# A four-layer kernel on one core: first trip's transfers and norm moved, decay mixed first, and a new merge of its two stages

## The chip, the cores and the metric

The kernel runs on one core of a Trainium2 chip. The metric is the device time of one execution in microseconds, the median of several runs. TensorE is called PE here, VectorE DVE, ScalarE ACT, GpSimd POOL and SyncE SP.

## What is computed

Eight batch elements of 128 x 256 go through four layers, each of which also reads a context `ctx` of the same shape:

```python
# layer 0: non-local block, without softmax
y = (theta(x)^T @ phi(ctx) / 256) @ g(ctx);  x = batchnorm(w(y)) + x
# layer 1: 16 heads of width 8, softmax over 256 keys, mean and std of the values
mean, ex2 = attn @ v, attn @ (v * v);  std = sqrt(relu(ex2 - mean * mean))
x = (masked_instance_norm(x) * std + mean) * mask
# layer 2: self attention, cross attention (16 heads of width 16), feed forward with gelu, each behind a layernorm
# layer 3: a recurrent block behind a layernorm
sx = shift(xa) - xa
xxx = tanh((xa + sx * maa_x) @ maa_w1)              # five parts of 32
xm = xa + sx * (maa_stack + xxx @ maa_w2)           # five mixes: k, w (decay), v, r, g
w = exp(-exp(time_decay + tanh(xw @ td_w1) @ td_w2))
out_t = r_t @ (u * k_t v_t + s);  s = k_t v_t + w_t * s
x1 = x + (groupnorm(out) * silu(xg @ Wg)) @ Wo
x = x1 + sigmoid(xr2 @ Wfr) * (relu(xk2 @ Wfk)^2 @ Wfv)
```

## The kernel before

**Trips and stages.** The eight elements are worked on in pairs, four trips. A trip has two stages: A is layers 0 and 1, B is layers 2 and 3. `trips` (L384) issues stage A of trip 0 alone ("first A"), then three times stage A of trip i merged with stage B of trip i-1, and last stage B of trip 3 alone ("last B"). PSUM is divided: `PA` (four banks) belongs to A, `PB` (four banks) to B.

**The merge.** Each engine's stage is a generator that yields the name of a phase before the code of that phase. `PHASES_A` and `PHASES_B` (L304 to L328) are the phases of a stage in order, and `AMONG` (L332) says how many A phases follow which B phase. `walk` (L376) takes each engine's generators through that one order. Every engine executes its own instructions strictly in the order written; semaphores tie the engines together.

**Stage A.** `pg` to `q` are the products of layer 0 and the projections of layer 1. The keys (`split(1)`) and queries (`split(0)`) are split into three bf16 parts each, written to DRAM and read back stacked (`sp_stage_a`, L394: five key writes, three key reads of 384 KB, six query writes of 64 KB, six query reads of 192 KB). `("s", b, h)`: two score matmuls for head h of element b (L1161) and the DVE maximum (L754). `("max", b)`: the maxima are transposed, split in three and sent through DRAM into the query stack. `norm` and `unit` (L766 to L785): the instance norm's moments on DVE, one square root on ACT (L560), the normalised input. `("t", b, h)`: two matmuls of shifted scores (L1187), the exponential on ACT (L566), and after each group of four heads 16 matmuls with the values (L1201). The first of them waits (L1178 to L1181) for the maxima's parts of both elements and for the squared values. `("o", b, q)`, `var`, `x2`: output transposes, standard deviation, layer output.

**Stage B.** `ATTENTION` (L311) lists four attentions u = 0 to 3 (self for two elements, cross for two): `score` (16 matmuls, L1303; DVE scales and masks four heads at a time, L876; POOL adds the fill for forbidden places, L476), `max` (L884), `exp` (ACT, L608), `turn` (transposes, L1318, and copies), `ctx` (L1332), `tail`, `res`; `norm`, `hat`, `query` make the cross queries. Then come the feed forward (`ff`, L1370; `ff2`, L1259) and layer 3. For layer 3, `tx` (L1381) gives the tanh input, `("mix", f)` is two PE products, two DVE operations (L971) and one POOL addition (L487) for each of the five mixes in the order k, w, v, r, g. `td1`, `td2` make the decay from mix w (L1401, L1409; ACT L649 to L656), `v3`, `k3`, `r3` project mixes v, k, r (L1245). `ruk` is r * u * k on DVE (L983). The four `("spread", e, half)` are eight matmuls each (L1428) that spread V over PB's banks; DVE multiplies them by K (L997) and runs four scans (L1002); POOL multiplies the states by R (L493). `sum`, `g3`, `sum1` (L1438, L1245, L1448) add them up, and `centre`, `gvar`, `og`, `wo`, a layernorm, `xk`, `fr`, `fv` finish the layer. The last tanh (L685) needs ACT's table for tanh.

**Fillers.** `warmed` (L1081) wraps PE's two stages. Ahead of the code of a phase, its waits too, it issues as many bf16 matmuls of 128 x 256 on the identity (L1088) as the table `WARM` gives for that phase. Their result is used by nobody. There are four tables: "first A", "A" (trips 1 to 3), "B" (trips 0 to 2) and "last B". For "first A" they go to `PB` and are always issued. For the other three they go where `spare[0]` points, and where it is `None` none is issued: that is from phase `k` to `("s", 0, 0)`, from `("max", 0)` to `("s", 1, 3)` and from `("max", 1)` to `x2` of the stage A that is merged with them. In last B, `spare[0]` always points somewhere, so each of its numbers counts.

Of the kernel before, what the change touches and what calls it, by code (L numbers as in the profile page):

```python
# [15 lines left out]
ALU = mybir.AluOpType  # L16
# [46 lines left out]
CHAIN = {"dve_a": 32, "dve_b": 25, "act_b": 3}  # L63


def four_layers(nc, x, ctxt, kv_mask, self_mask, cross_mask, cols, rows, wa, ww_t, theta_w, wh, wo, w_ff1, w_ff2,
                w3, maa_w1, maa_w2, td_w1, td_w2, sel, gather, out):
    with ExitStack() as stack:
# [128 lines left out]
        XMX = [XM4[:, f] for f in range(NF - 1)] + [XI]  # L197
# [55 lines left out]
        sc_mm, sc_masked, sc_filled = sem("sc_mm", 8), sem("sc_masked", 16), sem("sc_filled", 16)  # L253
# [53 lines left out]
        for b in range(PAIR):  # L307
# [18 lines left out]
        PHASES_B += ["td1", "v3", "td2", "k3", "r3", "ruk"]  # L326
        PHASES_B += [("spread", e, half) for e in range(2) for half in range(2)]
# [4 lines left out]
        AMONG = ((2, ('ln', 0)), (1, ('hat', 0)), (2, ('score', 0, 0)), (1, ('max', 0, 0)), (2, ('exp', 1, 3)),  # L332
                 (3, ('sums', 1)), (1, ('turn', 1, 3)), (1, ('ctx', 1, 0)), (1, ('ctx', 1, 1)), (1, ('hat', 1, 1)),
                 (4, ('max', 2, 1)), (1, ('move', 2)), (1, ('exp', 2, 2)), (1, ('score', 3, 0)), (1, ('max', 3, 0)),
                 (3, ('exp', 3, 0)), (2, ('turn', 3, 1)), (1, ('sums', 3)), (1, ('turn', 3, 3)), (2, ('ctx', 3, 0)),
                 (1, ('ln', 2)), (3, ('hat', 2)), (3, ('ff', 0)), (1, ('ff', 2)), (3, ('ff', 3)), (1, ('ln', 3)),
                 (4, ('hat', 3)), (3, 'tx'), (1, ('mix', 0)), (2, ('mix', 1)), (2, ('mix', 2)), (1, ('mix', 3)),
                 (4, ('mix', 4)), (2, 'td1'), (1, 'v3'), (2, 'k3'), (2, 'ruk'), (2, ('spread', 0, 1)),
                 (4, ('spread', 1, 0)), (3, ('spread', 1, 1)), (1, 'sum'), (2, 'g3'), (4, 'bonus'), (1, 'centre'),
                 (2, 'og'), (1, 'wo'))  # L340

        def order():

            left, after = list(PHASES_A), {}
            for n, phase in AMONG:
# [5 lines left out]
        WARM = {"first A": {'pg': 20, 'mt': 1, 'bt': 2, 'q': 6, ('s', 0, 0): 24, ('s', 0, 3): 1, ('s', 0, 5): 1,  # L351
# [5 lines left out]
                "last B": {('hat', 0): 24, ('q', 0): 5, ('score', 1, 0): 2, ('move', 0): 1, ('turn', 0, 1): 3,  # L357
                        ('turn', 0, 3): 7, ('ctx', 0, 1): 6, ('tail', 0): 1, ('hat', 1, 0): 8,
                        ('sums', 1): 2, ('turn', 1, 3): 2, ('tail', 1): 2, ('hat', 1, 1): 12,
                        ('score', 3, 0): 3, ('turn', 2, 2): 2, ('ctx', 2, 1): 6, ('turn', 3, 2): 7,  # L360
                        ('turn', 3, 3): 4, ('tail', 3): 2, ('hat', 2): 16, ('ff', 0): 4, 'ff2': 5,
                        ('hat', 3): 18, 'tx': 13, ('mix', 0): 3, 'v3': 1, ('spread', 0, 0): 3,
# [31 lines left out]
        def sp_stage_a(sp, it):  # L394
# [19 lines left out]
            sp.wait_ge(k_out, due(k_out, it, K_SLOTS * 16))  # L414
            for i in range(NSPLIT):
                sp.dma_start(KS[NSPLIT * D1 * i:NSPLIT * D1 * (i + 1), :, :],
                             k_dram[i:i + NSPLIT].rearrange("s d h n -> (s d) h n")).then_inc(stack_in, 16)
# [290 lines left out]
        def dve_stage_a(dve, it):  # L708
# [73 lines left out]
            for b in range(PAIR):  # L782
                last = v.tensor_scalar(XN[:, b, :], X1[:, b, :], IST[:, 4, b:b + 1], IST[:, 7, b:b + 1], ALU.subtract, ALU.mult)
# [756 lines left out]
```

## Time and profile before

| | |
|---|---|
| Median of 3 runs | 826.32 us (825.03 to 836.0) |
| The profiled execution | 828.23 us |
| Its span, first to last instruction | 826.1 us |
| PE busy | 666.4 us, 81% |
| DVE busy | 540.4 us, 65% |
| ACT busy | 352.7 us, 43% |
| POOL busy | 166.7 us, 20% |
| Mean granted clock of PE | 0.933 of full |

First A fills the span up to about 108 us, the three merged trips take about 184 us each, and last B runs from about 668 us to the end. Busy time says how long an engine had an instruction in it. For PE it includes the time in which a matmul drains while the next could already enter.

### The profile page before, as it was taken

What the parts mean: (1) busy time and instruction counts of PE and PEld (TensorE: products, weight loads), DVE (VectorE), ACT (ScalarE), POOL (GpSimd) and SP (SyncE); (2) the same over time, 40 slices, a digit from 0 to 9 for tenths busy, and PEclk for the clock granted to TensorE, in tenths of its full rate; (3) what the DMA queues carried; (4) which work ended last, traced back from release to release, by engine and by line L of the source; (5) the groups of instructions that cost most, each with busy time, mean ns of one, the idle gap of its engine ahead of it and who ended that gap; (6) DMA issues with size and microseconds to landing.
All of it is one profiled execution on the core that took longest, in us unless ns stands there. A gap on an engine that the chain in (4) does not pass through costs nothing.

```text
span 826.1 us, 11976 instructions
## 1 busy us (share of the span) xinstructions
PE 666.4 (81%) x4568; PEld 479.1 (58%) x4568; DVE 540.4 (65%) x1122; ACT 352.7 (43%) x955; POOL 166.7 (20%) x148
## 2 busy tenths in 40 slices
PE   6297777878899688878899688778899688887796
PEld 4133456656567466656567466556566476665575
DVE  4194358887549668897549668987549647834554
ACT  1004527444544246554634247454543247651113
POOL 5000005320033105220024005320114014501210
PEclk9757989989899899999999899999999899999989
DMA  2682016000000106000000115000000000000000
GB/s 63 155 339 77 1 55 136 7 3 1 4 1 1 35 28 136 21 3 2 2 1 8 29 47 135 1 3 3 1 1 8 1 13 1 2 1 1 0 1 13
DMA packets 15769, 27.69 MB, mean 34 GB/s; under 512 B 2893, under 2 KB 13693, under 8 KB 14333
## 3 DMA queue, kind: packets, MB, share of 16 engines
q1 hardware_dynamic: 11360, 16.80, 8.6%
q10 hardware_dynamic: 3648, 9.55, 3.2%
q0 software_dynamic: 704, 0.59, 0.3%
q8 instruction: 36, 0.59, 0.3%
q14 instruction: 21, 0.16, 0.1%
HBM read 21.41 MB, written 5.51 MB: 33 GB/s over the span
## 4 chain that ended last, share of the span: by engine, by line
PE 54%; DVE 30%; ACT 7%; issue 3%; DMA 3%; POOL 2%; SPq 1%; ACTq 0%; DVEq 0%
PE PB L1245 6%; PE PB L1259 5%; DVE MX L754 4%; PE PB L1370 3%; DVE AREA_B L1002 3%; PE PA L1201 3%; PE PB L1303 3%; PE PA L1088 3%; PE PB L1332 3%; PE PA L1187 2%; PE PB L1318 2%; PE PB L1340 2%; PE PB L1438 2%; DVE AREA_C L876 2%; PE PB L1448 2%
## 5 line engine op out<-in xcount | busy, mean ns | idle before, releaser
L566 ACT ACTIVATE AREA_A<-PA 128x512 f32<-128x512 f32 x128 | 70.9, 595 | 56.4 <-PE PA L1187 56.1
L754 DVE TENSOR_REDUCE MX<-PA 128x2 f32<-128x512 f32 x128 | 80.9, 680 | 20.1 <-PE PA L1161 19.5
L1088 PE MATMUL PA<-ident 128*128 128x256 bf16 x499 | 76.1, 291 | 13.5 <-DVE X L812 8.9
L1161 PE MATMUL PA<-KS,QS 96*128 96x256 bf16 x256 | 52.7, 321 | 22.9 <-DMA QS<-q_parts 15.2
L1088 PEld LDWEIGHTS PA<-ident 128*128 128x128 bf16 x499 | 49.8, 104 | 29.6 <-DVE X L812 9.9
L608 ACT ACTIVATE AREA_B<-AREA_B,NMX 128x128 f32<-128x128 f32 x128 | 49.5, 390 | 13.6 <-DVE NMX L884 13.6
L487 POOL TENSOR_TENSOR AREA_B<-AREA_B,LNT 128x512 f32<-128x512 f32 x16 | 20.2, 1269 | 171.4 <-DVE AREA_B L971 171.1
L1187 PE MATMUL PA<-QS,KS 128*128 128x256 bf16 x256 | 46.7, 294 | 8.5 <-ACT AREA_A L566 6.6
L608 ACT ACTIVATE AREA_C<-AREA_C,NMX 128x128 f32<-128x128 f32 x128 | 49.5, 390 | 4.3 <-DVE NMX L884 3.4
L1002 DVE TENSOR_TENSOR_SCAN AREA_B<-WS,AREA_B 128x256 f32<-128x256 f32 x64 | 51.0, 855 | 0.5
L1161 PEld LDWEIGHTS PA<-KS,QS 96*128 96x128 bf16 x256 | 23.0, 106 | 43.0 <-DVE MX L754 22.3
L493 POOL TENSOR_TENSOR AREA_B<-AREA_B,R 128x1024 f32<-128x1024 f32 x12 | 28.3, 2356 | 80.2 <-DVE AREA_B L1002 80.2
L1187 PEld LDWEIGHTS PA<-QS,KS 128*128 128x128 bf16 x256 | 21.1, 101 | 35.1 <-ACT AREA_A L566 23.8
L793 DVE COPY OT<-PA 128x256 f32<-128x256 f32 x32 | 13.2, 420 | 42.5 <-PE PA L1201 42.5
L467 POOL MEMSET AREA_B<- 128x1024 f32 x4 | 3.8, 951 | 173.4 <-DVE X L812 87.5
L1303 PE MATMUL PB<-AREA_B 32*128 32x128 f32 x512 | 36.9, 283 | 0.5 <-DVE AREA_B L876 0.2
L1303 PEld LDWEIGHTS PB<-AREA_B 32*128 32x128 f32 x512 | 31.1, 186 | 9.7 <-issue 9.1
L1201 PE MATMUL PA<-AREA_A,VV 128*32 128x256 f32 x512 | 34.6, 391 | 0.0
L1428 PE MATMUL PB<-AREA_C,SEL 128*128 128x256 f32 x128 | 29.8, 382 | 3.4 <-ACT R L665 1.9
L1370 PE MATMUL PB<-LNT,W 128*128 128x256 f32 x128 | 29.6, 381 | 0.8 <-DVE LNT L838 0.4
L476 POOL TENSOR_TENSOR AREA_B<-AREA_B,SFILL 128x512 f32<-128x512 f32 x16 | 19.9, 1267 | 50.8 <-DVE AREA_B L876 50.8
L1318 PE MATMUL PB<-ident,AREA_B 128*128 128x128 f32 x128 | 20.8, 287 | 11.6 <-DVE AREA_B L888 6.0
(270 smaller groups left out, 1510.4 us busy)
## 6 DMA issues: line engine op xcount, KB each, us to landing
KS<-k_parts SPq DMA_DIRECT2D x12, 384.0 KB
QS<-q_parts SPq DMA_DIRECT2D x24, 192.0 KB
k_parts<-AREA_A SPq DMA_DIRECT2D x20, 128.0 KB, 2.4
W<-in_w_ff_dram ACTq DMA_DIRECT2D x2, 1024.0 KB, 11.6
W<-in_w_dram ACTq DMA_DIRECT2D x1, 2048.0 KB, 16.9
q_parts<-AREA_A SPq DMA_DIRECT2D x24, 64.0 KB, 2.1
WH<-in_wh_dram ACTq DMA_DIRECT2D x1, 1536.0 KB, 6.4
CTX<-in_ctxt_dram SPq DMA_DIRECT2D x4, 256.0 KB, 2.8
```

The source lines that it names most:

```text
L566: nc.scalar.activation(PT[:, u % (2 * G), :, :], PA[:, u % 2, :], ACT.Exp).then_inc(t_exp, 1)
L608: last = nc.scalar.activation(SM[u % 2][:, h, :], SM[u % 2][:, h, :], ACT.Exp, bias=NMX2[u % 2][:, h:h + 1], accum_out=RS2[u % 2][:, n:n + 1])
L754: v.tensor_reduce(MX[:, b, :, h], PA[:, u % 3, :].rearrange("p (q k) -> p q k", q=2), AX.X, ALU.max).then_inc(s_max, 1)
L1002: last = v.tensor_tensor_scan(ST3[:, e, j, :], WS[:, e, :, :].rearrange("p b t -> p (b t)"), KV3[:, j, :, :].rearrange("p b t -> p (b t)") ...
L1088: nc.tensor.matmul(to, pattern[:, 0:128], pattern, start=True, stop=True)
L1161: last = mm(PA[:, u % 3, q * N:(q + 1) * N], QS[0:K_SCORES, b, h, q * 128:(q + 1) * 128], KS[0:K_SCORES, h, b * N:(b + 1) * N], start=True ...
L1187: last = mm(PA[:, u % 2, k * N:(k + 1) * N], KS[:, h, o:o + 128], QS[:, b, h, :], start=True, stop=True)
L1201: last = mm(PA[32 * g:32 * g + 32, 2 + t % 2, 0:N], VV[:, 2 * b + k, VC * hh:VC * hh + 32], PT[:, (b * H1 + hh) % (2 * G), k, :], start=(k ...
L1245: last = mm(PB[:, bank, e * T:(e + 1) * T], w(c, e), src(c), start=(c == 0), stop=(c == 1))
L1259: last = mm(PB[:, bank + b, 0:N], src(c, b), w(c), start=(c == 0), stop=(c == n - 1))
L1303: last = mm(PB[:, bank + k, t * C:(t + 1) * C], QT[32 * g:32 * g + 32, t, b * C:(b + 1) * C], KT[a][32 * g:32 * g + 32, t // 2, b * C:(b + ...
L1370: last = mm(PB[:, o // 2, (o % 2) * T:(o % 2 + 1) * T], W1[:, c, o * P:(o + 1) * P], LNT[:, c, :], start=(c == 0), stop=(c == 1))
```

## The change

1. **First trip, transfers.** The three key reads of trip 0 are issued behind the first element's three query writes, instead of ahead of all six. Later trips are as before.
2. **First trip, norm.** In trip 0 the moments, the square root and the unit step stand in phase `q`, behind the query split, instead of behind the second maximum.
3. **A wait moved.** The waits for both elements' maxima parts and for the squared values move from the first shifted-score matmul to the first value matmul.
4. **Mixes.** They are made in the order w, v, k, r, g. `td1`, `v3` and `k3` follow in that order, the first two spreads stand ahead of `r3`, and `ruk` stands between the scans of e = 0 and e = 1. Mix r gets a buffer of its own.
5. **Fill.** For u = 3 POOL fills only the first four heads of each half of the scores, and DVE fills the other four.
6. **Table.** At `xk` ACT takes a tanh of one column, so that the table is there ahead of the last tanh.
7. **Merge.** `AMONG` and all four tables of `WARM` are new.

```diff
-CHAIN = {"dve_a": 32, "dve_b": 25, "act_b": 3}
+CHAIN = {"dve_a": 32, "dve_b": 27, "act_b": 3}
...
+        FILLED = {(u, g): 4 * u + g + 1 if u < 3 else 13 + g // 2 for u in range(4) for g in range(4)}
+        MIXES = (1, 2, 0, 3, 4)
+        XMX = [XM4[:, f] for f in range(3)] + [AREA_B[:, 4096:4608].rearrange("p (e n) -> p e n", e=2), XI]
...
-        PHASES_B += ["td1", "v3", "td2", "k3", "r3", "ruk"]
-        PHASES_B += [("spread", e, half) for e in range(2) for half in range(2)]
+        PHASES_B += ["td1", "v3", "td2", "k3", ("spread", 0, 0), ("spread", 0, 1), "r3", "ruk", ("spread", 1, 0), ("spread", 1, 1)]
...
                 for part in range(NSPLIT):
                     sp.dma_start(q_dram[b, part].rearrange("d h n -> h d n"),
                                  QKP[:, 0, part, b * N:(b + 1) * N]).then_inc(q_out[b], 16)
+                if it == 0 and b == 0:
+                    read_keys()
...
+            if it == 0:
+                act.wait_ge(ivar_ready, due(ivar_ready, it, 1))
+                nc.scalar.activation(IST[:, 6, :], IST[:, 5, :], ACT.Sqrt).then_inc(istd_ready, 1)
             yield ("s", 0, 0)
...
             yield "xk"
+            nc.scalar.activation(cell_act[:, :], eps[:, :], ACT.Tanh)
...
             split(0).then_inc(qp_ready, 1)
+            if it == 0:
+                moments()
+                unit()
...
+                        if u == 3 and k:
+                            dve.wait_ge(sc_masked, due(sc_masked, it, 4 * u + g + 1))
+                            step(v.tensor_tensor(SM[u % 2][:, 4 * g:4 * g + 4, :], SM[u % 2][:, 4 * g:4 * g + 4, :],
+                                                 CFILL[:, u % 2, :].unsqueeze(1).to_broadcast([P, 4, C]), ALU.add))
...
                     if h == 0:
                         pe.wait_ge(maxp_in[b], due(maxp_in[b], it, 16))
-                        if b == 0:
-                            pe.wait_ge(m_parts, due(m_parts, it, PAIR))
-                            pe.wait_ge(vsq_ready, due(vsq_ready, it, 1))
...
+                if e:
+                    yield "r3"
+                    pe.wait_ge(mix_ready, due(mix_ready, it, 4))
+                    pe.wait_ge(kv_ready, due(kv_ready, it, 1))
+                    project(0, lambda c, n: W3[:, c, 0, n * P:(n + 1) * P], lambda c: XMX[3][:, c, :]).then_inc(r3_mm, 1)
...
+                    if (e, half) == (0, 0):
                         pe.wait_ge(v3_ready, due(v3_ready, it, 1))
+                        pe.wait_ge(w_ready, due(w_ready, it, 1))
+                        pe.wait_ge(mix_used, due(mix_used, it, 5))
+                    if (e, half) == (0, 1):
                         pe.wait_ge(k3_ready, due(k3_ready, it, 1))
...
-                "last B": {('hat', 0): 24, ('q', 0): 5, ('score', 1, 0): 2, ('move', 0): 1, ('turn', 0, 1): 3,
...
+                "last B": {('ln', 0): 7, ('hat', 0): 20, ('q', 0): 3, ('max', 0, 0): 9, ('score', 1, 0): 3, ('exp', 0, 1): 1,
+                        ('move', 0): 18, ('exp', 0, 2): 1, ('exp', 0, 3): 20, ('max', 0, 1): 10,
...
+                        ('exp', 1, 1): 10, ('turn', 1, 0): 1, ('tail', 0): 1, ('move', 1): 20,
+                        ('exp', 1, 2): 21, ('res', 0): 22, ('norm', 0): 18, ('turn', 1, 1): 6,
...
+                "B": {('ln', 0): 14, ('hat', 0): 3, ('q', 0): 22, ('kv', 0): 12, ('score', 0, 0): 17, ('score', 0, 1): 6,
...
+                        ('turn', 1, 3): 2, ('ctx', 1, 0): 1, ('tail', 1): 7, ('max', 2, 0): 8,
+                        ('exp', 2, 0): 20, ('res', 1): 23, ('norm', 1): 6, ('score', 2, 1): 7,
```

Many numbers of the new tables stand at phases where `spare[0]` is `None`, or that PE doesn't have. Counted in the two orders phase by phase, with `spare[0]` as it stands at each, these are the fillers that are really issued:

| Fillers issued | before | after |
|---|---|---|
| first A, up to `("s", 0, 0)` | 53 | 54 |
| first A, scores and maxima (`("s", 0, 1)` to `("max", 1)`) | 14 | 127 |
| first A, `("t", 0, 0)` to `x2` | 58 | 196 |
| a stage A of trips 1 to 3 | 15 | 67 |
| a stage B of trips 0 to 2 | 66 | 210 |
| both of these, between the first score and the second maximum | 46 | 244 |
| last B, `("hat", 0)` | 24 | 20 |
| last B, `("q", 0)` to `("res", 3)` | 75 | 556 |
| last B, `("hat", 2)` to the end | 157 | 133 |
| the whole program | 624 | 1917 |

In last B the largest blocks ahead of one working phase are 87 ahead of `("turn", 1, 1)`, 44 ahead of `("hat", 2)`, 40 ahead of `("kv", 1)`, 38 ahead of `("hat", 1, 1)` and 37 ahead of `("turn", 3, 1)`. In a merged trip it is 57 ahead of `("s", 0, 10)`. At `g3` of last B 24 fillers become 1.

## Rows read from the trace of the kernel before

**Rows 1.** The chain that ended last, share of the span by engine.
```profile
PE 54%; DVE 30%; ACT 7%; issue 3%; DMA 3%; POOL 2%; SPq 1%; ACTq 0%; DVEq 0%
```
**Rows 2.** By stretch: length, busy us of PE, PEld, DVE, ACT, POOL; granted clock; DMA.
```profile
41.00:63.00 22.00, 20.60 (x80) 7.19 (x77) 20.90 (x37) 0.00 (x0) 0.00 (x0) 0.50 0.87 336
72.00:108.00 36.00, 26.22 (x242) 13.37 (x242) 9.90 (x26) 19.17 (x34) 0.00 (x0) 0.95 0.00 1
668.00:733.00 65.00, 57.11 (x521) 44.55 (x520) 45.36 (x97) 40.41 (x159) 21.77 (x21) 1.00 0.02 5
336.00:392.00 56.00, 45.31 (x385) 34.65 (x383) 48.76 (x98) 26.64 (x98) 10.74 (x10) 0.97 0.01 2
...
29.60:67.10 37.50, 24.49 (x97) 9.70 (x98) 24.12 (x44) 0.00 (x0) 0.00 (x0) 0.50 0.84 274
```
**Rows 3.** The fillers' line: count, ns min/median/max, first and last start.
```profile
L1088 PE MATMUL PA<-ident x499: 270/273/421, 108.4 to 815.7; 128*128 128x256 bf16 x167
...
L1088 PE MATMUL PB<-ident x125: 272/273/421, 6.7 to 102.6; 128*128 128x256 bf16 x125
```
**Rows 4.** Timeline at `g3`: start, length, engine, line, operation [idle before].
```profile
792.11 2.78 PE L1088 MATMUL PA<-ident 128*128 128x256 bf16 x24
...
794.73 1.89 PE L1245 MATMUL PB<-XI,W 128*128 128x256 f32 x8
```
**Rows 5.** PE's groups in 668 to 733: busy, mean ns | idle before.
```profile
L1088 PE MATMUL PA<-ident 128*128 128x256 bf16 x110 | 15.2, 273 | 0.0
```
**Rows 6.** Timeline of the first trip's transfers.
```profile
25.09 1.12 SPq L416 DMA_DIRECT2D KS<-k_parts  x3
...
26.25 3.75 SPq L422 DMA_DIRECT2D q_parts<-AREA_A  x6
35.03 2.33 SPq L427 DMA_DIRECT2D QS<-q_parts  x6
...
40.66 1.44 PE L1161 MATMUL PA<-KS,QS 96*128 96x256 bf16 x6 [15.22 <-DMA QS<-q_parts]
41.28 4.28 DVE L754 TENSOR_REDUCE MX<-PA 128x2 f32<-128x512 f32 x7 [15.36 <-PE PA L1161]
```
**Rows 7.** Timeline from the first trip's norm to its first exponentials.
```profile
63.19 0.60 PE L1170 MATMUL PA<-ident,MX 128*16 128x128 f32 x2 [0.33 <-DVE MX L754]
...
70.09 0.20 ACT L560 ACTIVATE IST<-IST 128x2 f32<-128x2 f32 x1 [46.54 <-DVE IST L778]
...
71.29 0.69 DVE L785 TENSOR_TENSOR X<-X,MF 128x512 f32<-128x512 f32 x1
71.60 2.82 ACT L566 ACTIVATE AREA_A<-PA 128x512 f32<-128x512 f32 x5
```
**Rows 8.** Timeline of layer 3 in last B, mixes to first scan.
```profile
760.00 4.93 POOL L487 TENSOR_TENSOR AREA_B<-AREA_B,LNT 128x512 f32<-128x512 f32 x4 [37.68 <-DVE AREA_B L971]
...
762.55 1.13 PE L1401 MATMUL PB<-AREA_B,TW 128*64 128x256 f32 x4 [1.44 <-POOL AREA_B L487]
...
768.26 3.72 PE L1245 MATMUL PB<-AREA_B,W 128*128 128x256 f32 x16
...
772.70 0.88 DVE L983 SCALAR_TENSOR_TENSOR AREA_C<-R,col,AREA_C 128x256 f32<-128x256 f32 x2 [4.70 <-ACT R L665]
772.87 5.42 PE L1428 MATMUL PB<-AREA_C,SEL 128*128 128x256 f32 x24 [0.56 <-ACT R L665]
...
774.87 1.22 DVE L997 TENSOR_TENSOR AREA_B<-PB,AREA_C 128x1016 f32<-128x1016 f32 x1 [1.20 <-PE PB L1428]
```
**Rows 9.** The chain in last B at the fourth attention's fill: start, us, what.
```profile
715.32 2.51 POOL AREA_C L476 x2
```
**Rows 10.** Timeline of the last tanh.
```profile
819.90 1.28 ACT L685 ACT_TABLE_LOAD   x1
...
821.19 0.60 ACT L685 ACTIVATE R<-PB 128x512 f32<-128x512 f32 x1
821.82 0.42 DVE L1048 SCALAR_TENSOR_TENSOR R<-R,PB 128x256 f32<-128x256 f32 x1 [4.49 <-ACT R L685]
```

More of the change, by code:

```diff
@@ new lines, in four_layers @@
+        AMONG = ((2, ('ln', 0)), (1, ('hat', 0)), (2, ('score', 0, 0)), (1, ('max', 0, 0)), (3, ('exp', 1, 3)),
+                 (2, ('query', 0)), (1, ('sums', 1)), (4, ('ctx', 1, 0)), (3, ('norm', 1)), (1, ('exp', 2, 1)),
+                 (1, ('max', 2, 1)), (1, ('exp', 2, 2)), (1, ('score', 3, 0)), (1, ('sums', 2)), (2, ('ctx', 2, 1)),
+                 (1, ('move', 3)), (1, ('exp', 3, 3)), (1, ('turn', 3, 2)), (3, ('turn', 3, 3)), (1, ('ln', 2)),
+                 (3, ('hat', 2)), (2, ('ff', 0)), (1, ('ff', 1)), (1, ('ff', 2)), (3, ('ff', 3)), (5, ('ln', 3)),
+                 (1, ('hat', 3)), (4, 'xi'), (1, 'tx'), (2, ('mix', 0)), (3, ('mix', 1)), (3, ('mix', 2)), (1, 'td1'),
+                 (3, 'v3'), (2, 'td2'), (1, 'k3'), (2, ('spread', 0, 0)), (3, ('spread', 0, 1)), (2, 'r3'),
+                 (1, ('spread', 1, 0)), (2, ('spread', 1, 1)), (5, 'bonus'), (1, 'centre'), (1, 'gvar'), (1, 'og'),
+                 (1, ('ln', 4)))
@@ L413, in sp_stage_a, with read_keys @@
             sp.dma_start(KS[ROW_MASK:ROW_MASK + 1, :, :], mask_dram.rearrange("(o h) n -> o h n", o=1)).then_inc(stack_in, 16)
[L414 to L417, printed above, removed]
+            def read_keys():
+                sp.wait_ge(k_out, due(k_out, it, K_SLOTS * 16))
+                for i in range(NSPLIT):
+                    sp.dma_start(KS[NSPLIT * D1 * i:NSPLIT * D1 * (i + 1), :, :],
+                                 k_dram[i:i + NSPLIT].rearrange("s d h n -> (s d) h n")).then_inc(stack_in, 16)
+            if it:
+                read_keys()
             yield "q"
@@ L483, in pool_stage_b @@
                     nc.gpsimd.tensor_tensor(RSD[:, b:b + 1], VEP[:, b:b + 1], minus_half[:, :], ALU.pow).then_inc(ln_rsd, 1)
-            for f in range(NF):
-                yield ("mix", f)
-                pool.wait_ge(mix_used, due(mix_used, it, f + 1))
+            for n, f in enumerate(MIXES):
+                yield ("mix", n)
+                pool.wait_ge(mix_used, due(mix_used, it, n + 1))
                 nc.gpsimd.tensor_tensor(XMX[f][:, :, :], XMX[f][:, :, :], LNT[:, :, :], ALU.add).then_inc(mix_ready, 1)
@@ L766, in dve_stage_a @@
             yield "norm"
[L767 to L785 removed]
+            if it:
+                moments()
+            yield "unit"
+            if it:
+                unit()
             for b in range(PAIR):
@@ L966, in dve_stage_b @@
             last.then_inc(xi_ready, 1)
-            for f in range(NF):
-                yield ("mix", f)
-                dve.wait_ge(mix_mm, due(mix_mm, it, f + 1))
+            for n, f in enumerate(MIXES):
+                yield ("mix", n)
+                dve.wait_ge(mix_mm, due(mix_mm, it, n + 1))
                 for e in range(2):
-                    last = v.scalar_tensor_tensor(out=XMX[f][:, e, :], in0=PB[:, f % 4, e * T:(e + 1) * T],
+                    last = v.scalar_tensor_tensor(out=XMX[f][:, e, :], in0=PB[:, n % 4, e * T:(e + 1) * T],
                                                   scalar=cv("stack", 2 * f + e), in1=SX[:, e, :], op0=ALU.add, op1=ALU.mult)
@@ L1384, in pe_stage_b @@
             last.then_inc(tx_mm, 1)
-            for f in range(4):
-                yield ("mix", f)
-                if f == 0:
+            for n, f in enumerate(MIXES[:4]):
+                yield ("mix", n)
+                if n == 0:
                     pe.wait_ge(tx_ready, due(tx_ready, it, 1))
                 for e in range(2):
-                    last = mm(PB[:, f, e * T:(e + 1) * T], MW2[DM * f:DM * f + DM, e * P:(e + 1) * P], TX[DM * f:DM * f + DM, :],
+                    last = mm(PB[:, n, e * T:(e + 1) * T], MW2[DM * f:DM * f + DM, e * P:(e + 1) * P], TX[DM * f:DM * f + DM, :],
                               start=True, stop=True)
@@ L1439, in pe_stage_b @@
             yield "g3"
+            pe.wait_ge(mix_ready, due(mix_ready, it, 5))
             pe.wait_ge(kv_ready, due(kv_ready, it, 4))
```

149 lines of the change are left out of this document (89 added, 60 removed), and 44 rows, old and new, of the table WARM.

## The prediction

> **What bounds the kernel now.** I read the chain that ended last first: PE holds 54% of it and DVE 30% [rows 1], so what is put into PE's queue is paid unless PE waited there. Next I read the busy time by stretch [rows 2]. While an attention of stage B runs beside the scores of stage A (336 to 392 us, one such stretch in each merged trip), PE is busy 45.3 and DVE 48.8 of 56 us: two engines, both nearly full. While last B runs its attention alone (668 to 733 us), PE is busy 57.1 of 65 us, and the granted clock is 1.00. In the first trip's scores (41 to 63 us) DVE is busy 20.9 of 22 us and the clock is at 0.50, its lower level of 1.2 GHz. In 72 to 108 us, the value part of first A, PE is busy 26.2 of 36 us.
>
> Last I read what a filler is. All 624 are in the trace, 499 and 125 [rows 3]. One alone lasts 0.27 us, but 24 in a row hold the queue from 792.11 to 794.73 us, 0.109 us each [rows 4]. So a filler costs 0.109 us of PE's queue, and the other 0.16 us of a lone one is a drain that the next instruction can overlap. Behind each of them the next phase's wait has not begun to be looked at: a filler is free only if the phase would have waited that long anyway.
>
> **The fillers, which decide this change.** The change is described by its moves, but it issues 1917 fillers instead of 624. The 1293 more are 1293 x 0.109 = 141 us of PE's queue, and PE's idle time is 826.1 - 666.4 = 160 us of the span, in many small waits.
>
> *Last B, attention.* 556 instead of 75, 481 more: 52.4 us in a stretch of 65 us. PE's idle time there is 65 - 57.1 = 7.9 us [rows 2]. To that come the drains at the ends of some 50 phases, 0.16 us each, 8 us, and I allow 4 more for what I can't see: 20 us at most. The 110 fillers of before in that window had no idle time ahead of them [rows 5]. Lower bound of the loss 52.4 - 20 = 32.4 us, upper 52.4. The big blocks (87 ahead of one turn, 40 ahead of the second keys, 37 ahead of another turn) stand where PE hardly waited, but a late PE also shortens waits further on. I take 40.
>
> *Merged trips.* Between first score and second maximum 244 instead of 46, 198 more, 21.6 us. PE's idle time in 336 to 392 us is 10.7 us, with about 50 drains 8 more, 19 in all. Lower bound 2.6 us a trip, upper 21.6. DVE idles only 7.2 us of these 56, and it lives on PE's results: what makes PE late by more than that makes DVE late. The block of 57 (6.2 us) alone stands between the output product and the layernorm that it feeds. I take the middle, 11 a trip.
>
> *First A.* In the scores 113 more, 12.3 us at 0.109 and twice that at the clock of 0.50. DVE sets the pace there, and PE at the upper clock would need less than half of it; denser work should bring that clock earlier. Bounds 1 and 12, I take 5. In the value part 138 more, 15.0 us, against 9.8 us of idle time [rows 2], part of it unusable: 49 fillers, 5.3 us, stand ahead of one value product. Bounds 5 and 15, I take 8.
>
> **The moves.**
> - *Transfers of the first trip.* The key reads were issued at 25.09, the six query writes from 26.25, and their end let the query reads go at 35.03; the first score ran at 40.66, waiting for them [rows 6]. Now three query writes go first, and the keys follow at about 28.1 (half of 3.75 us behind 26.25). The same bytes must be in before the first score, from a start 3 us later, but the query reads of the first element are issued at once behind them, without the round trip at 35. I expect it to cancel: +1, bounds -4 and +3.
> - *Norm and wait.* DVE idles 15.4 us ahead of the first maximum [rows 6], which covers the moved moments and unit step (together under 72.0 - 63.2 = 8.8 us [rows 7]). The square root and its table then no longer stand at 70.09, and the first exponential ran at 71.60 [rows 7]. It will wait for the transposes of 63.19, the 8 fillers and the product, and start at about 65.3. But 20 fillers of the old table, which lay inside this wait, are kept behind the second product and now end at about 67.6 instead of being covered. Gain 4.7, bounds 0 and 6.3. On ACT's queue the moved root stands in front of the issue of stage B's weights, which wait for the last query reads anyway.
> - *Mixes and spreads.* In last B POOL made four mixes from 760.00 in 4.9 us and `td1` followed the second [rows 8]. With w first, `td1` and `v3` can run one addition, 1.2 us, earlier. `k3` and `r3` together took 3.72 us from 768.26, and the first spread ran at 772.87, waiting for r's copy [rows 8]. Without `r3` it can run behind `k3`, at 770.1, so 2.8 us earlier; the 0.88 us of r * u * k move behind the first scans but stay on DVE, which is the pace there. Gain in last B 1.2 + 2.8 - 0.9 = 3.1, bounds 1 and 5. In the merged trips PE also has stage A's heads there, and I take 2 of it, bounds 0 and 4. The new wait for the fifth mix ahead of the first spread has nothing behind it but that spread, and POOL and DVE have passed the fifth mix by 767.
> - *`g3`.* Its 24 fillers become 1: 2.5 us less ahead of `g3`, on the way to the last sum [rows 4]. Bounds 1.2 and 2.6, I take 2.6.
> - *Fill.* Two POOL additions in a row, 2.51 us, are on the chain [rows 9]. Now POOL does one while DVE does the other in 0.69 (the price of such an addition in rows 7). It saves at most half of that on the path, 1.25, and costs DVE 2 x 0.69 = 1.4 a trip. Gain 0.6 in each of four, bounds -0.5 and 1.2.
> - *Table.* The load, 1.28 us, ends at 821.18 and the tanh follows [rows 10]. With the table there tanh can start when its product is ready, at about 820.3, but the second half of DVE's last step waits for PE. Gain 0.5 in each of four, bounds 0.3 and 1.3. The trace has the tanh start 0.01 us behind the load, so a load costs 1.28 here. The Trainium skill (ScalarE: Activation LUTs, "What ACT_TABLE_LOAD costs") adds a drain of about 1.38 us to every switch, 2.66 in all; by that estimate the four would give up to 5 us more. The trace agrees with the page on the load itself and shows no such drain between load and tanh.
>
> **The sum.** First A: +5 +8 +1 -4.7 = +9.3. Three merged trips: 3 x (11 - 2 - 0.6 - 0.5) = +23.7. Last B: 40 - 3.1 - 2.6 - 0.6 - 0.5 = +33.2. Together +66. The profiled execution took 828.2 us, which gives 894; it stands 1.9 above the median of 826.3, and against that I forecast **892 us**.
>
> **The rivals.**
> - *The waits take it.* Every free slot of PE's queue is filled: last B 32.4 - 6.8, a merged trip 2.6 - 3.1, first A 1 + 5 + 1 - 4.7. Together +26, 853 us; with the moves' gains at their upper bounds, 840. For it speaks that PE's idle time is 160 us in all; against it, that these waits are for DVE and ACT, which themselves wait for PE. Chance 0.10, of which 0.03 lie in 843 to 850 and 0.04 below.
> - *Faster.* The new merge puts PE's waits where the blocks stand, and the fillers cost nothing; the moves give 3.7 + 9.3 + 6.8 = 20 us, so 806 us. It decides if last B's attention has 52 us of free queue instead of 20. Rows 2 and 5 speak against it: nothing of stage A is merged there, so a new merge can't make room. Chance 0.03.
> - *The clock pays.* Fillers keep PE at 2.4 GHz. 37.5 us at 0.50 stand in 29.6 to 67.1 [rows 2], of which 11 are an idle PE waiting for transfers and most of the rest DVE's time; and where the fillers were added the clock was 0.97 and 1.00 already, so there is 56 x 0.03 = 1.7 us a trip to win, and none in last B. 892 - 3 x 1.7 - 2 = 885 us. Chance 0.08, inside the range. The Trainium skill (TensorE: Matmul & The Clock Gate, "HAM oscillation — how this bites in real kernels") says that idle gaps drop the engine to half rate and advises to keep it busy. By that rule the denser queue is a gain, of the size just given; the trace agrees that the clock is low where PE idles in the first trip, but it has hardly any low clock left where the new fillers stand.
> - *Every block is exposed.* Chains that were overlapped run one behind the other: last B +52.4, merged trips +21.6 each, first A +28, less half of the gains: +135, 961 us. Chance 0.08 for all above 930.
>
> **How the numbers follow.** The forecast, with the clock rival and the upper part of the first rival, has 0.82 for 850 to 930. Below stand 0.03 for 843 to 850, 0.04 for the waits taking nearly all of it with every gain at its upper bound, and 0.03 for the faster case; above 930 stand 0.08. All low ends at once would give 840 and all high ones 970, and neither is likely: the range is 850 to 930. A measurement of this kernel tells 2%, 16.5 us, from no change, 810 to 843. Faster 0.03, within 0.04, slower 0.93.
>
> **What would show it.** PE's fillers 1917, with busy time near 800 us although the useful matmuls are the same. Last B's attention, from its first projections to its last residual, 95 to 117 us instead of 65, with DVE and ACT idle where PE's blocks stand, above all ahead of `("turn", 1, 1)`. The merged trips 187 to 203 us each instead of 184. In the first trip the square root inside the wait for transfers and the first exponential within 3 us of the second maximum's transposes; first score between 37 and 44 us. The first spread of last B right behind `k3`, POOL's single fills for u = 3, and no table load ahead of the last tanh. The forecast is wrong if blocks of fillers take less than 0.109 us each, or if PE's waits in last B turn out longer than 20 us.

## The result and the profile after

The changed kernel takes **922.4 us**, the median of 4 runs (918.8 to 924.5). The kernel before takes 825.7 us beside it, so the ratio is 1.113 (95% interval 1.105 to 1.122). It is 96.7 us slower, where 66 were forecast. The profiled execution took 920.5 us with a span of 918.7, which is 92.6 more than the span before. Times below are medians of all runs, and ratios leave out two executions that stood above the others of their kernel at a lower granted clock: the profiled one of e5 (1264.6 us, 0.55), whose trace is therefore not used, and one of e11 (851.7 us, 0.899).

Of the page after, first the busy time, then the chain by engine and its two costliest lines, then the costliest groups (busy, mean ns | idle before):

```profile
PE 784.5 (85%) x5861; PEld 612.3 (67%) x5861; DVE 558.9 (61%) x1130; ACT 354.5 (39%) x959; POOL 157.3 (17%) x140
...
PE 69%; DVE 20%; ACT 4%; DMA 3%; issue 2%; SPq 1%; POOL 0%; ACTq 0%; DVEq 0%
PE PA L1177 16%; PE PB L1348 5%; PE PB L1334 4%; DVE AREA_B L1091 3%; PE PB L1177 3%; PE PB L1421 3%; PE PB L1459 3%; PE PA L1290 3%; PE PB L1392 3%; PE PA L1250 3%; PE PA L1273 3%; PE PB L1407 2%; PE PB L1429 2%; PE PB L1355 2%; DVE AREA_B L1086 2%
...
L1177 PE MATMUL PA<-ident 128*128 128x256 bf16 x1540 | 203.6, 279 | 11.8 <-DVE X L894 8.9
...
L1177 PE MATMUL PB<-ident 128*128 128x256 bf16 x377 | 54.6, 282 | 6.7 <-DMA THW<-in_theta_w_dram 6.7
```

L1177 is the fillers' line: 1540 + 377 = 1917 of them were issued, as counted. The line that computes nothing is now the costliest of the chain, 16% and 3%. PE's share of the chain rose from 54% [rows 1] to 69% and DVE's fell from 30% to 20%.

Stretches of the kernel after, in the columns of [rows 2] (length, busy us of PE, PEld, DVE, ACT, POOL, granted clock, DMA). The last line is the same attention as the third, in the kernel before:

```profile
43.30:68.70 25.40, 24.53 (x194) 19.81 (x194) 21.62 (x37) 1.28 (x1) 0.00 (x0) 0.89 0.89 332
73.30:114.40 41.10, 36.36 (x372) 25.69 (x369) 8.19 (x23) 18.75 (x32) 0.00 (x0) 0.99 0.01 2
...
722.40:828.60 106.20, 104.97 (x986) 90.39 (x987) 47.14 (x93) 39.01 (x156) 19.00 (x18) 1.00 0.01 1
371.90:419.90 48.00, 43.58 (x404) 36.06 (x402) 33.60 (x67) 18.27 (x75) 5.77 (x6) 0.96 0.01 3
...
670.30:732.70 62.40, 54.77 (x499) 42.67 (x500) 43.84 (x91) 38.68 (x156) 21.42 (x20) 1.00 0.01 1
```

The third row is the attention of last B. It had 499 matmuls in 62.4 us and now has 986 in 106.2 us, and PE idles 1.2 us of it. The 487 more are the 481 of the table and 6 ahead of `("hat", 2)`. Some of the blocks on PE:

```profile
779.45 1.13 PE L1429 MATMUL PB<-WO,AREA_B 128*128 128x256 f32 x4
780.42 3.44 PE L1177 MATMUL PA<-ident 128*128 128x256 bf16 x30
783.79 1.16 PE L1392 MATMUL PB<-AREA_B 32*128 32x128 f32 x16
784.88 4.32 PE L1177 MATMUL PA<-ident 128*128 128x256 bf16 x38
789.04 0.38 PE L1439 MATMUL PB<-ident,SX 128*128 128x128 f32 x2
```

The block of 38 takes 4.2 us of the queue (784.88 to 789.04), 0.109 each as in [rows 4], and the transpose behind them starts at their end, with no idle time in its row.

By the first instruction of each phase in the two traces, the time went here:

| Stretch | before | after | difference |
|---|---|---|---|
| start to the first score | 40.7 | 43.3 | +2.6 |
| scores of first A, to the second maximum | 22.5 | 25.4 | +2.9 |
| to the third product `("t", 0, 2)` | 9.1 | 4.6 | -4.5 |
| rest of first A, to `x2` | 32.8 | 41.2 | +8.4 |
| `x2` to stage B's first `hat` | 10.1 | 12.1 | +2.0 |
| three merged trips, `hat` to `hat` | 555.1 | 595.9 | +40.8 |
| last B, attention, to layer 2's last wave | 62.4 | 106.2 | +43.8 |
| last B, the rest, to `fv` | 87.4 | 83.2 | -4.2 |

### The profile page after: what moved, and what is told of

Read it like the earlier page. It is cut to its first block, busy times and chain, and to the rows that moved or that the text cites. A ratio compares the mean times of both kernels' runs of the same rounds, so it can differ in the third digit from the quotient of the medians.

```text
span 918.7 us, 14593 instructions
## 1 busy us (share of the span) xinstructions
PE 784.5 (85%) x5861; PEld 612.3 (67%) x5861; DVE 558.9 (61%) x1130; ACT 354.5 (39%) x959; POOL 157.3 (17%) x140
## 4 chain that ended last, share of the span: by engine, by line
PE 69%; DVE 20%; ACT 4%; DMA 3%; issue 2%; SPq 1%; POOL 0%; ACTq 0%; DVEq 0%
PE PA L1177 16%; PE PB L1348 5%; PE PB L1334 4%; DVE AREA_B L1091 3%; PE PB L1177 3%; PE PB L1421 3%; PE PB L1459 3%; PE PA L1290 3%; PE PB L1392 3%; PE PA L1250 3%; PE PA L1273 3%; PE PB L1407 2%; PE PB L1429 2%; PE PB L1355 2%; DVE AREA_B L1086 2%
## 5 line engine op out<-in xcount | busy, mean ns | idle before, releaser
L1177 PE MATMUL PA<-ident 128*128 128x256 bf16 x1540 | 203.6, 279 | 11.8 <-DVE X L894 8.9
L1177 PEld LDWEIGHTS PA<-ident 128*128 128x128 bf16 x1540 | 150.4, 100 | 42.7 <-DVE X L894 10.0
L1250 PE MATMUL PA<-KS,QS 96*128 96x256 bf16 x256 | 48.8, 294 | 19.9 <-DMA QS<-q_parts 19.5
L1177 PE MATMUL PB<-ident 128*128 128x256 bf16 x377 | 54.6, 282 | 6.7 <-DMA THW<-in_theta_w_dram 6.7
L1273 PE MATMUL PA<-QS,KS 128*128 128x256 bf16 x256 | 46.7, 291 | 12.0 <-ACT AREA_A L634 11.5
L1177 PEld LDWEIGHTS PB<-ident 128*128 128x128 bf16 x377 | 37.4, 101 | 15.5 <-DMA THW<-in_theta_w_dram 6.7
L1250 PEld LDWEIGHTS PA<-KS,QS 96*128 96x128 bf16 x256 | 26.0, 105 | 28.0 <-issue 21.8
L1273 PEld LDWEIGHTS PA<-QS,KS 128*128 128x128 bf16 x256 | 22.5, 101 | 31.8 <-ACT AREA_A L634 22.4
L975 DVE COPY AREA_C<-PB 128x512 f32<-128x512 f32 x24 | 16.5, 687 | 27.9 <-PE PB L1407 27.9
```

The costliest lines, as they stand in the source:

```text
L1177: nc.tensor.matmul(to, pattern[:, 0:128], pattern, start=True, stop=True)
L1250: last = mm(PA[:, u % 3, q * N:(q + 1) * N], QS[0:K_SCORES, b, h, q * 128:(q + 1) * 128], KS[0:K_SCORES, h, b * N:(b + 1) * N], start=True ...
L1273: last = mm(PA[:, u % 2, k * N:(k + 1) * N], KS[:, h, o:o + 128], QS[:, b, h, :], start=True, stop=True)
```

## The experiments

Ratios are to the kernel before on the same chip. The kernel before had a median of 827.5 beside the first four kernels, 827.2 beside the next four, and 833.0 beside the last four.

**e1_old_fillers.** The changed kernel with the old filler tables; every move and the new merge stay.

```diff
-        WARM = {"first A": {'pg': 7, 'mt': 10, 'k': 6, 'bt': 9, 'y': 3, 'q': 7, ('s', 0, 0): 12, ('s', 0, 3): 2,
...
+        WARM = {"first A": {'pg': 20, 'mt': 1, 'bt': 2, 'q': 6, ('s', 0, 0): 24, ('s', 0, 3): 1, ('s', 0, 5): 1,
...
```

> The changed kernel with all its moves and its new merge, but with the four filler tables of the kernel before. Theory (the loss is the 1293 added fillers): the changed kernel's 922 us less what its stretches with new fillers lost against before, 44 in last B's attention, 3 x 15 in the merged scores, about 13 in the first trip: 815 to 825 us, at or just under the kernel before. Rival (the new merge or the moves cost a good part of the 97 us themselves): over 840 us.

Measured: 838.1 us, ratio 1.011 (1.006 to 1.015). It lies between the two ranges. So the new tables cost 922.4 - 838.1 = 84.3 us. But the moves lose about 11. They were forecast to gain 20, or 17 without `g3`, whose single filler belongs to the tables and not to this run. The granted clock fell too, from 0.933 to 0.904 over the span, with the same 624 fillers. By the same phases as in the table above, the two traces differ by 2 us up to stage B's first `hat`, 11 in the merged trips, 2 in last B's attention and -3.5 behind it.

**e2_new_fillers_only.** The kernel before with the new tables alone.

> The kernel before with nothing changed but the four filler tables, which are the new ones. Theory: the whole loss and without the moves' gains, 920 to 935 us. Rival (the fillers hurt only in the new merge's order, or the moves cost): under 900 us.

Measured: 933.6 us, ratio 1.126 (1.119 to 1.133), as expected. In the old order the same tables cost 106 us, 22 more than in the new one. But they aren't the same fillers:

```profile
L1133 PE MATMUL PA<-ident 128*128 128x256 bf16 x1705 | 218.4, 276 | 13.5 <-DVE X L857 8.9
...
L1133 PE MATMUL PB<-ident 128*128 128x256 bf16 x377 | 55.6, 284 | 6.8 <-DMA THW<-in_theta_w_dram 6.8
```

In the old merge `spare[0]` points somewhere at other phases, and 1705 + 377 = 2082 are issued, 165 more than 1917. At 0.109 us each that is, as an estimate, 18 of the 22 us. They stand in the merged trips, which take 608 us here and 596 in the changed kernel; last B's attention takes 106 us in both.

**e3_no_fillers** and **e4_before_no_fillers.** The changed kernel and the kernel before with four empty tables.

> The changed kernel without any filler. Theory (new fillers pay nothing): within 2% of the run with the old tables, 810 to 835 us, and the clock lower than 0.94. Rival (fillers keep the clock up and pay for themselves): well over the run with the old tables, 850 us or more.

> The kernel before without any filler. If its 624 fillers pay through the clock, it is slower than 826 us, by up to some 15 us; if they only cost queue, it is 826 or a little less. Theory: 826 to 842, since the old blocks stand inside waits.

Measured: 856.2 us, ratio 1.032 (1.025 to 1.039), and 850.1 us, ratio 1.025 (1.018 to 1.032). For e3 the rival held, and e4 lost more than I expected. Both are slower than the same kernel with the 624 old fillers, by 18 and by 23 us. Last B's attention in e4, then its whole span, in the columns of [rows 2]:

```profile
678.30:747.90 69.60, 53.15 (x408) 41.25 (x408) 44.02 (x91) 38.78 (x156) 21.42 (x20) 0.86 0.00 1
...
0.00:849.90 849.90, 637.82 (x3944) 447.89 (x3944) 540.55 (x1122) 352.41 (x955) 166.78 (x148) 0.89 0.12 33
```

Without the 91 fillers this attention takes 69.6 us instead of 62.4, at a granted clock of 0.86 instead of 1.00, although PE has fewer instructions. A stretch at half clock takes half its length off the mean, so by the mean clock, 0.891 against 0.933, TensorE is at its lower level of 1.2 GHz for 2 x 0.109 x 850 = 185 us instead of 111. So the old fillers do pay, through the clock. In the changed order that time is 195 us without fillers (e3, 0.886), 161 with the 624 (e1, 0.904) and 108 with the 1917 (0.941). So the added fillers did bring the clock up, by 53 us less at the lower level, and the kernel still became 84 us slower: their place in the queue costs more than the clock gives back. The Trainium skill (TensorE: Matmul & The Clock Gate, "HAM oscillation — how this bites in real kernels") advises to lay out the work so that TensorE isn't left idle and stays at its upper clock. The trace agrees for the first 624, which gain 18 and 23 us, and the next 1293 show its limit.

**e5_last_b_old** and **e6_merged_old.** The changed kernel with the old table for last B's attention (75 fillers instead of 556), and with the old tables for the merged trips.

> The changed kernel, but in last B's attention (first projections to last residual) the fillers of the kernel before, 75 instead of 556. Theory: these 481 fillers are exposed beyond PE's waits, so the time falls from 922 by about 41 us (last B lasted 189.4 us from its first layernorm to its last product, and 148.4 with the old tables): 878 to 885 us. If only what exceeds 20 us of free queue were exposed (32 us): 890. Rival (the loss has little to do with this stretch): over 905.

> The changed kernel, but in the three merged trips the fillers of the kernel before, 81 a trip instead of 277. Theory: a merged trip falls from 198 to 188 us, so 888 to 895 us in all. If the attention stretch's whole 15 us a trip came back: 877.

Measured: 879.6 us, ratio 1.060 (1.051 to 1.069), and 888.2 us, ratio 1.072 (1.062 to 1.083). Both as expected: the added fillers of last B's attention are worth 43 us, those of the merged trips 34 us.

**e8_moves_old_merge.** Every move, with the old merge and the old tables. In the old merge only the places of `ruk` and the second spread are swapped, as the new order needs.

```diff
-                 (4, ('mix', 4)), (2, 'td1'), (1, 'v3'), (2, 'k3'), (2, 'ruk'), (2, ('spread', 0, 1)),
+                 (4, ('mix', 4)), (2, 'td1'), (1, 'v3'), (2, 'k3'), (2, ('spread', 0, 1)), (2, 'ruk'),
```

> All moves, with the merge of before (the two entries at the first spreads and at r * u * k swapped, since these phases changed places) and the filler tables of before. Theory (with the old fillers the moved code alone is near neutral, and the new merge costs 4 us a trip): 818 to 828 us. Rival (the moves themselves cost the 12 us that the changed kernel with the old tables is slower by): 835 or more.

Measured: 840.4 us, ratio 1.015 (1.006 to 1.024). Missed; the rival held. The old merge is no faster than the new one (838.1 us in e1), so the new merge is not what loses; the moves are.

**e9_transfers_back.** As e8, with the first trip's key reads ahead of the query writes again.

```diff
-            if it:
-                read_keys()
+            read_keys()
...
-                if it == 0 and b == 0:
-                    read_keys()
```

> As the run with all moves and the old merge, but the first trip's key reads are issued ahead of the query writes again. Theory (the move delays the first score, 44.6 against 40.7 us): 2 to 5 us faster than that run, first score near 41 us. Rival (the transfers' order cancels, as was predicted): within 1 us of it.

Measured: 839.0 us, ratio 1.012 (1.005 to 1.019). The first score comes at 39.8 instead of 44.6 us, as expected, and in the traces stage B's first `hat` 5.2 us earlier. But the whole gains 1.4 us by the medians, which is under the 2 to 5 expected and less than their spread can tell.

The trace of e9 showed where the rest lies. Last B, unit 3, its first half of heads, DVE, ACT and POOL (start, length):

```profile
727.58 1.27 POOL L487 TENSOR_TENSOR AREA_C<-AREA_C,CFILL 128x512 f32<-128x512 f32 x1 [4.92 <-DVE AREA_C L907]
...
728.13 1.26 DVE L913 TENSOR_TENSOR AREA_C<-AREA_C,CFILL 128x512 f32<-128x512 f32 x1
...
729.43 0.69 DVE L924 COPY AREA_B<-PB 128x512 f32<-128x512 f32 x1
730.03 0.24 DVE L928 RECIPROCAL RR<-RS 128x16 f32<-128x16 f32 x1
730.19 1.21 DVE L920 TENSOR_REDUCE NMX<-AREA_C 128x4 f32<-128x512 f32 x2
...
730.86 0.40 ACT L625 ACTIVATE AREA_C<-AREA_C,NMX 128x128 f32<-128x128 f32 x1
```

DVE's half of the fill takes 1.26 us, not the 0.69 that I had priced, and the maxima stand behind it in DVE's order. The first exponential comes 3.28 us after POOL's fill begins.

**e10_fill_on_pool.** As e9, with the fill of unit 3 back on POOL for all four groups.

```diff
-                    for g in (2 * i, 2 * i + 1)[:1 if u == 3 else 2]:
+                    for g in (2 * i, 2 * i + 1):
...
-                        if u == 3 and k:
-                            dve.wait_ge(sc_masked, due(sc_masked, it, 4 * u + g + 1))
-                            step(v.tensor_tensor(SM[u % 2][:, 4 * g:4 * g + 4, :], SM[u % 2][:, 4 * g:4 * g + 4, :],
-                                                 CFILL[:, u % 2, :].unsqueeze(1).to_broadcast([P, 4, C]), ALU.add))
```

> Four old filler tables, the old merge with the new layer-3 order, the first trip's key reads ahead of the query writes again, the norm early: as the run with the transfers put back, and with unit 3's fill undone as well, so that GpSimd adds it to all four groups. Theory one (the halved fill is what the moves lose by: VectorE's addition stands ahead of its maxima in its own order and takes 1.26 us beside GpSimd's 1.27): the stretch from layer 1's second feature wave to layer 2's goes back from 35.0, 33.4, 37.0 and 25.9 us to about 33, 31, 32.5 and 23.5, some 12 us less in all: 825 to 829 us. The stretch from layer 3's first spread to the state product's sum stays at 15 us. Rival (the fill is neutral, and the 12 us belong to the new layer-3 order and to the clock): 834 us or more, and those four stretches stay.

Measured: 826.2 us, ratio 0.994 (0.991 to 0.998), 13 us under e9. The four stretches from `("hat", 1, 1)` to `("hat", 2)` went from 35.0, 33.4, 37.0 and 25.9 us to 33.0, 30.8, 32.5 and 23.4, as before the change (32.9, 30.8, 32.3 and 23.4). The same place in e10:

```profile
713.36 2.50 POOL L487 TENSOR_TENSOR AREA_C<-AREA_C,CFILL 128x512 f32<-128x512 f32 x2 [4.92 <-DVE AREA_C L907]
...
714.68 0.69 DVE L915 TENSOR_REDUCE NMX<-AREA_C 128x4 f32<-128x512 f32 x1
...
715.40 0.40 ACT L625 ACTIVATE AREA_C<-AREA_C,NMX 128x128 f32<-128x128 f32 x1 [0.29 <-DVE NMX L915]
```

The two fills in a row are longer than the shared ones, but DVE can take the first group's maximum behind the first of them, and the exponentials start 2.04 us after POOL begins. That is 1.24 us earlier. Of the eight halves in the kernel each gains between 1.2 and 1.7 us: from the end of the first group's mask to the first exponential they take 33.5 us together in e9 and 22.0 in e10. These 11.5 us are what the four stretches gained (131.3 - 119.7 = 11.6). The rest of the 13 is not the fill: ahead of the first fill, where the two kernels are the same, the trace of e9 is 2.4 us behind, because the maxima's parts landed later (PE waits 1.95 us for them).

**e11_fill_all_on_dve.** As e9, with all four groups of unit 3 filled by DVE and none by POOL.

> As the run with the transfers put back, but VectorE adds the fill to all four groups of unit 3 and GpSimd to none. It tells how much of the addition's 1.26 us is its own work. Theory one (an operation of VectorE with two operands in SBUF stands still while GpSimd's elementwise operation runs): without GpSimd's addition each of the four takes 0.69 us, like the copies of 128x512 around it, 1.38 us for a half where 1.26 us stood, and the time stays within 4 us of that run's 839: 835 to 843. Rival (the addition with its repeated operand costs VectorE 1.26 us whoever works beside it): four of 1.26, each half's exponentials 1.3 us later, eight times: 845 us or more.

Measured: 840.2 us, ratio 1.010 (1.006 to 1.015), as theory one expected. The fill's line on DVE, in e9 and then in e11 (ns min/median/max):

```profile
L913 DVE TENSOR_TENSOR AREA_C<-AREA_C,CFILL x8: 1261/1265/1270, 171.9 to 733.4; 128x512 f32<-128x512 f32 x8
```
```profile
L913 DVE TENSOR_TENSOR AREA_C<-AREA_C,CFILL x16: 691/692/694, 169.7 to 729.4; 128x512 f32<-128x512 f32 x16
```

All 16 take 0.69 us when POOL is not at work, and all 8 take 1.26 beside POOL's. The same instruction, with the same operands: its second half-microsecond is a wait for POOL. Yet e11 gains nothing on e9. Without the wait DVE has two additions of 0.69 ahead of its maxima instead of one of 1.26, and it is what stands ahead of the maxima that counts.

**e13_ruk_half.** As e10, but r * u * k is computed for the first 128 of its 256 columns alone; the other half of the product is left out.

```diff
-                        last = v.scalar_tensor_tensor(out=RUK[:, c, :], in0=R3[:, c, :], scalar=cv("u", c), in1=K3[:, c, :],
+                        last = v.scalar_tensor_tensor(out=RUK[:, c, 0:128], in0=R3[:, c, 0:128], scalar=cv("u", c), in1=K3[:, c, 0:128],
```

> As the run with the fill back on GpSimd, but r*u*k is computed for the first 128 of its 256 columns alone (the other half of the product is left out). In the run with the transfers put back the pair of products took 2.93 us at 794.58, beside GpSimd's 2.50 us from 794.74, and 0.88 us before, where GpSimd was idle. If the second product waits until GpSimd's operation has ended: the pair takes 2.4 to 2.8 us and the time stays at the 825 to 829 of its neighbour. If the two engines share a rate: the pair takes half of 2.93, about 1.5 us, and the stretch from the first spread to the sum falls from 15 to 13.6.

Measured: 825.1 us, ratio 0.992 (0.988 to 0.996). The pair of products on DVE and POOL's product beside it, in e10 and then in e13:

```profile
779.11 2.93 DVE L1013 SCALAR_TENSOR_TENSOR AREA_C<-R,col,AREA_C 128x256 f32<-128x256 f32 x2
...
779.26 2.50 POOL L506 TENSOR_TENSOR AREA_B<-AREA_B,R 128x1024 f32<-128x1024 f32 x1 [2.37 <-DVE AREA_B L1035]
```
```profile
776.20 2.67 DVE L1013 SCALAR_TENSOR_TENSOR AREA_C<-R,col,AREA_C 128x128 f32<-128x128 f32 x2
...
776.36 2.36 POOL L506 TENSOR_TENSOR AREA_B<-AREA_B,R 128x1024 f32<-128x1024 f32 x1 [2.37 <-DVE AREA_B L1035]
```

Half the work took 2.67 us instead of 2.93. It is a wait until POOL has finished, not a shared rate. The Trainium skill (SBUF — State Buffer, "SBUF: two separate sides") states just this: a DVE instruction with two SBUF inputs and a GpSimd instruction that reads SBUF take the same ports by an exclusive lock, and the second blocks until the first ends. The trace agrees in the rows of the fill and of the products, with 0.69 against 1.26 us, and 2.93 against the 0.88 of [rows 8], where POOL was idle.

**e12_kept_parts.** The kernel before with the early norm, the moved waits, tanh's early table and one filler at `g3`.

> The kernel before with only the parts that gained: the first trip's norm ahead of the scores and its two waits moved to the first value product, tanh's table loaded at xk, and one filler instead of 24 at g3 in the last B. Old transfers, old layer-3 order, old fill, old merge, old fillers. Theory one (each of them is worth what it was worth inside the changed kernel): 2.7 us in the first A (as measured with the transfers put back), 2.6 at g3, 0.5 at the last tanh: 825.7 less 5.8, that is 818 to 822. Rival (they are given back by the clock, as the other gains were): 824 to 829.

Measured: 825.1 us, ratio 0.992 (0.988 to 0.996). The absolute time is in the rival's range. The ratio looks like that of theory one, (825.7 - 5.8) / 825.7 = 0.993, but it is taken against a kernel before with a median of 833.0. Of its 31 runs there, 13 took 825 to 829 us at a granted clock of 0.931 to 0.937 and 18 took 831 to 837 at 0.916 to 0.929. Against the first 13, with a median of 826.9, the gain is 1.8 us, 0.2%. The trace shows both sides: 4.6 us gained by `x2` and 2.5 at `g3`, and some of it gone again at a lower clock. In the three merged trips the stretch from `("hat", 3)` to `("hat", 4)` takes 74.0, 73.9 and 74.0 us at a clock of 0.89, where it took 72.5, 71.0 and 71.0 at 0.91 and 0.93. So e12 and e10 (826.2 us) are as fast as the kernel before within what these runs can tell, and neither is shown to be faster.

## Why the prediction was right, and where it was wrong

**The direction held, the range held near its upper end, and so did the mechanism of the fillers. The moves went the other way: forecast as a gain, they were a loss, and that is nearly all of the 30 us by which the size was short.** The runs say in which terms.

**The fillers, +86 forecast (40 + 33 + 13), or +83.4 with the -2.6 of `g3`, which stands in the same tables; +84.3 measured** (e1). The parts are read from the traces of e1 and of the changed kernel, which differ in the tables alone. Last B's attention: 40 forecast, 43 by e5 and 42.3 by the traces (63.9 and 106.2 us). My lower bound let PE absorb 20 us, 7.9 of idle time, 8 of drains and 4 of what I couldn't see. It absorbed 52.4 - 43 = 9, hardly more than the idle time. The merged trips: 33 forecast, 34 by e6 and 30 by the traces. First A: 13 forecast, 9.4 by the traces up to stage B's first `hat`, where the scores run at a clock of 0.89 instead of 0.50, with DVE busy 21.6 of 25.4 us. That the sum is right to 1 us is partly luck: the errors of the parts, +3 and +1 against -4, cancel.

**The moves, -20 forecast, -17.2 without `g3`; +11 to +12.5 measured** (e1 against the kernel before). This is nearly the whole miss. Part of it may be the clock, which was 0.904 in e1; no run separates that from the waits. Move by move:

- *Fill: the step that failed most.* Forecast -0.6 in each trip, bounds -0.5 to +1.2 of gain; it cost 11.6 us in the trace, 13 by the medians (e9 to e10). The step "POOL does one while DVE does the other in 0.69" had two things wrong. I took 0.69 us from a row where POOL was idle, though in this very step POOL works beside it. And I halved POOL's 2.51 us on the path [rows 9], where DVE had needed only the first 1.25 of them for its first maximum, and DVE's own addition now stands ahead of that maximum. The second weighs at least as much: e11, where each addition takes 0.69, is no faster than e9.
- *Mixes and spreads.* Forecast -3.1 in last B, -2 in a merged trip. In e10 the last B reaches its first spread 2.4 us earlier from `tx` (15.4 us instead of 17.8), and loses 3.0 by the sum (14.9 instead of 11.9). The moved r * u * k, for which I allowed 0.9 us, takes 2.93 beside POOL's product. So the step "the 0.88 us of r * u * k move behind the first scans" was priced from where the product had stood, not from where it went. In the merged trips the stretch from `("hat", 3)` to `("hat", 4)` takes 73.3, 71.1 and 74.6 us in e10, 72.5, 71.0 and 71.0 before, and 74.0, 73.9 and 74.0 in e12, which has the old order of the mixes: the 2 us a trip don't show.
- *Transfers.* Forecast +1, bounds -4 to +3, measured +2.6 at the first score of the changed kernel and +4.8 with the old tables (e8 against e9), which is outside the bounds. The keys were read at 27.45 us, close to the 28.1 that I had worked out, but the six query reads from 30.70 landed for the first score at 43.30. The early query reads of the first element didn't bring it forward. Undone, it gave nothing that the medians can tell (e9).
- *Norm and wait.* Forecast -4.7, measured -4.5 in the changed kernel and -3.5 in e12, from the second maximum's transposes to the third product. In e1, e8 and e9 it is only -0.7 to -1.2, with a longer wait for the landing of the maxima's parts; why they land later there is open. The root runs at 29.88 us, inside the wait for transfers. The first exponential:

```profile
70.43 0.11 PEld L1273 LDWEIGHTS PA<-QS,KS 128*128 128x128 bf16 x2 [0.76 <-DMA QS<-max_parts]
...
70.86 1.09 ACT L634 ACTIVATE AREA_A<-PA 128x512 f32<-128x512 f32 x2 [11.90 <-PE PA L1273]
```

  It runs 2.2 us behind the transposes of 68.70, where it was 8.4 behind them [rows 7].
- *`g3`.* Forecast -2.6, measured -2.5 (e12, from the sum to `sum1`).
- *Table.* Forecast -0.5, measured -0.53: from the product of XI to DVE's first last step 4.70 us instead of 5.23. The load now stands where ACT would wait, with no drain ahead of it or behind it:

```profile
905.87 0.56 ACT L649 ACTIVATE LNT<-PB,col 128x256 f32<-128x256 f32 x1 [1.72 <-PE PB L1327]
906.45 1.28 ACT L748 ACT_TABLE_LOAD   x1
...
907.74 0.20 ACT L748 ACTIVATE cell_act<-eps 128x1 f32<-128x1 f32 x1
...
912.01 0.60 ACT L754 ACTIVATE R<-PB 128x512 f32<-128x512 f32 x1 [0.47 <-PE PB L1355]
```

  The load starts 0.02 us behind the end of the ACTIVATE before it, and the next ACTIVATE 0.01 us behind its end. So the drain of about 1.38 us that the Trainium skill (ScalarE: Activation LUTs, "What ACT_TABLE_LOAD costs") adds, and with it the estimate of up to 5 us more for the four loads, does not show here; the 1.28 of the rows does.

**The rivals.** "The clock pays" I had sized at 1.7 us a trip, by the clock of the kernel before. The moves themselves took the clock down to 0.904 (e1), and the added fillers brought it up to 0.941, more than I had thought there was to win; they still cost 84.3 us. I had also read the clock of the kernel before as given. e4 shows that it is bought: 23 us slower without any filler. "The waits take it" fails at 106.2 us for last B, and "faster" with it. "Every block is exposed" asked for 65 us in the merged trips, which lost 34.

**What the tables cost depends on the order.** They cost 106 us in the old order and 84 in the new one. The 165 more that are issued in the old order, an estimated 18 us of queue, are most of that difference (e2): a new merge changes the number of fillers too. About 4 us are left, too little for these medians to tell.

## What stays open

The first A's fillers were not undone alone: 84.3 - 43 - 34 leaves 7 us for them, and the traces 9.4. Where the merged trips' 34 us lie block by block was not tried either. How much of the moves' 11 us is the lower clock (0.904 against 0.933), and how much of that clock is due to the waits that the moves made, no run tells apart. The new layer-3 order was never undone alone.

## What to carry to other kernels

Price a block of dummy matmuls as queue time, the count times the length of one in a row, against only the idle time that the profile shows for PE in that stretch; and take all of them out once, to learn what the clock pays for them. Count in the trace how many were really issued, in every version, before two versions are compared. Price an instruction that moves from the row of its kind at the place where it goes, with what the neighbour engine does there: here a DVE operation on two SBUF operands that began behind a POOL elementwise operation took until POOL was done. Before a pair of operations is split over two engines, look at what the next reader needs first.

## What the runs showed of the hardware that I had not expected

- A DVE addition of 128x512 with both operands in SBUF took 0.69 us alone and 1.26 beside POOL's addition of 1.27 that had begun 0.55 us before (e9, e11). A pair of 128x256 products took 0.88 alone and 2.93 beside POOL's 2.50, and with half the columns still 2.67 (e13). Copies from PSUM and a maximum over one SBUF operand kept their 0.68 and 0.69 us beside POOL (e10).
- The scans, which also read two SBUF operands, take 2.44 us for four with POOL idle and 3.94 when POOL's 2.35 us product of the state begins ahead of them (both in e10).
- 624 dummy matmuls, 68 us of queue at 0.109 each, made the kernel 23 us faster than none (e4); 2082 in their place made the same kernel 106 us slower (e2), though the granted clock rose from 0.933 to 0.957.
